# Turning the attention probabilities of a window pair: eight transposes in place of 32 products with a unit matrix

## The chip, the cores and the metric

The kernel runs on one core of a Trainium2 chip. The metric is the device time of one execution in microseconds (us), the median of several runs. The engines are called TensorE (PE in the rows; PEld is its loading of weights), VectorE (DVE), ScalarE (ACT), GpSimd (POOL) and SyncE (SP). TensorE's clock has two levels, 2.4 GHz (granted clock 1.0) and 1.2 GHz (0.5); a granted clock between them is a mean over a stretch.

## What is computed

A tower over 8 images of 56 x 56 tokens with 64 channels: patch embedding, two Swin blocks (7x7 window attention with 8 heads of 8, the second one on shifted windows, each followed by an MLP), attention over each whole image, a mixture of experts, an RWKV block and a routed MLP. The change touches the window attention alone:

```python
WS = 7; N = WS * WS; NH = 8; HD = 8; SCALE = HD ** (-0.5)
xw = _window_partition(h)                         # h: the normalised tokens; shifted in block 1
qkv = (xw @ p['qkv_w'].T + p['qkv_b']).reshape(B_, N, 3, NH, HD).transpose(2, 0, 3, 1, 4)
q, k, v = (qkv[0], qkv[1], qkv[2])
attn = jnp.einsum('bhnd,bhmd->bhnm', q * SCALE, k)
attn = attn + p['rpb'][rpi].transpose(2, 0, 1)[None]   # and the mask of shifted windows
attn = jax.nn.softmax(attn, axis=-1)
o = jnp.einsum('bhnm,bhmd->bhnd', attn, v).transpose(0, 2, 1, 3).reshape(B_, N, C)
o = o @ p['proj_w'].T + p['proj_b']
```

## The kernel before

All numbers are f32. The partitions hold 64 channels of images 0 to 3 in their lower half and the same channels of images 4 to 7 in their upper half, so that most matmuls work on 64 rows and 64 columns of the array, four of them side by side. The window attention, function `window_attention(b, res, y, base)`, runs once for each of the two blocks. It goes over 32 chunks (`CHUNKS`). A chunk is a row of 8 windows in each half; it is worked off as 4 pairs (`PPC`) of windows `u` = 0, 1, in both halves at once. Nothing is a loop of the machine here: every instruction of the 128 pairs stands in the program, one after the other, for each engine.

The work on pair `p` passes through the engines in this order:

- `score(p)`, TensorE: 8 products of the queries (masked to heads 0 to 3 or 4 to 7, index `e`) with the keys, spread over 4 heads (`k`), into `S`. The queries of a window are the rows, 8 heads x 49 keys are the columns.
- `add_bias(p)` and `maximum(p)`, VectorE: adds the table of positions (`bias`, loaded from `rpb`) into `scores`, and takes the maximum per row and head into `stat`.
- `shift(p)`, GpSimd: subtracts the maximum.
- `expo(p)`, ScalarE: the exponential, into `probs`, where each head has 64 columns, 49 of them used.
- `turn(p)`, TensorE: turns the probabilities so that the keys become the rows. Before, these are 32 products of a head's probabilities with a 49 x 49 unit matrix (window `u`, `k`, half `r`, group of heads `e`), into `T`.
- `evacuate(p)`, ScalarE: copies `T` to `probsT`.
- `weigh(p)`, TensorE: 32 products of `probsT` with the values and with ones (for the denominators), into `O`.

Once a chunk, TensorE also does `keys_queries(c + 1)` (L330), `values(c + 1)` (L344) and `project(c - 2)` (L404), all through the bank pair `G`; VectorE spreads the keys (L555), copies the values (L566), `O` (L588) and the projection (L594); ScalarE makes the masked queries (L440) and the reciprocals of the denominators (L461, L466); GpSimd stages a chunk (L487), normalises (L500) and adds the residual (L505).

The order on TensorE is written out: in step `p` it does `score(p)`, then the step's part of the chunk's work, then `turn(p - 2)`, then `weigh(p - 3)`. ScalarE does `expo(p - 1)`, then `evacuate(p - 2)`. `turn` waits for its exponential and for the evacuation of the pair before; `weigh` waits for its evacuation.

```python
for p in range(PAIRS + 3):
    c, j = divmod(p, PPC)
    if p < PAIRS:
        score(p)
    if j == 0 and c + 1 < CHUNKS:
        keys_queries(c + 1)
    if j == 2 and c >= 2:
        project(c - 2)
    if j == 3 and c + 1 < CHUNKS:
        values(c + 1)
    if 0 <= p - 2 < PAIRS:
        turn(p - 2)
    if p >= 3:
        weigh(p - 3)
```

Of the kernel before, what the change touches and what calls it, by code (L numbers as in the profile page):

```python
# [9 lines left out]
C = 64  # L10
# [5 lines left out]
WIN = WS * WS  # L16
STRIP = WS * SIDE
# [3 lines left out]
HEADS, HD = 8, 8  # L21
# [42 lines left out]
def build(nc, dram, out):  # L64
# [9 lines left out]
    ACT = mybir.ActivationFunctionType  # L74
# [185 lines left out]
    def half(s):  # L260

        return slice(s * C, (s + 1) * C)

    def window_attention(b, res, y, base):

        name = f"wa{b}"
        with phase() as ctx:
# [6 lines left out]
            qm = sb("qm", [128, 2, 2, NW, C])  # L274
# [5 lines left out]
            scores = sb("scores", [128, 3, 2, HEADS * WIN])  # L280
            stat = sb("stat", [128, 3, 2 * HEADS])
            probs = sb("probs", [128, 2, 2, HEADS, C])
            probsT = sb("probsT", [128, 2, 2, STRIP])
            osum = sb("osum", [128, 2, STRIP])
            logs = sb("logs", [128, 2, STRIP])
            rec = sb("rec", [128, 2, STRIP])
# [17 lines left out]
            def win_cols(w):  # L304
                return slice(w * WIN, (w + 1) * WIN)
# [9 lines left out]
            def _(pe):  # L315
# [32 lines left out]
                def score(p):  # L348

                    c, j = divmod(p, PPC)  # L350
                    if j == 0:
                        pe.wait_ge(kexp_made, 4 * (c + 1))
                        pe.wait_ge(qm_made, 2 * (c + 1))
                    if p:
                        pe.wait_ge(biased, p)
                    for e in range(2):
                        for u in range(2):
                            for s in range(2):
                                w = 2 * j + u
                                mm = pe.matmul(S[half(s ^ u), u, e * 4 * WIN:(e + 1) * 4 * WIN], qm[half(s), c % 2, e, w, :],  # L360
                                               kexp[half(s), c % 2, :, win_cols(w)], start=True, stop=True)
                    mm.then_inc(scored, 1)

                def turn(p):

                    pe.wait_ge(exped, p + 1)
                    if p:
                        pe.wait_ge(evacuated, p)
                    for u in range(2):
                        for k in range(4):  # L370
                            for r in range(2):
                                for e in range(2):
                                    mm = pe.matmul(T[half(e), r, win_cols(u * 4 + k)],  # L373
                                                   probs[r * C:r * C + WIN, p % 2, u, e * 4 + k, :],
                                                   base("ident", r * C, WIN, r * C, r * C + WIN), start=True, stop=True)
                    mm.then_inc(turned, 1)

                def weigh(p):

                    c, j = divmod(p, PPC)  # L380
                    pe.wait_ge(evacuated, p + 1)
                    if j == 0:
                        pe.wait_ge(vexp_made, 2 * (c + 1))
                        if c:
                            pe.wait_ge(o_out, c)
                    for u in range(2):
                        w = 2 * j + u
                        for k in range(4):
                            for s in range(2):
                                for e in range(2):  # L390
                                    mm = pe.matmul(O[half(e ^ s), s, win_cols(w)], vexp[half(e), c % 2, s, w, k, :],  # L391
                                                   probsT[half(e), p % 2, s ^ u, win_cols(u * 4 + k)],
                                                   start=(k == 0), stop=(k == 3))
                    mm.then_inc(weighed, 1)

# [33 lines left out]
            def _(act):  # L429
# [20 lines left out]
                def evacuate(p):  # L450
                    act.wait_ge(turned, p + 1)
                    if p >= 2:
                        act.wait_ge(weighed, p - 1)
                    act.activation(probsT[:, p % 2, :, :], T[:, :, 0:STRIP], ACT.Copy).then_inc(evacuated, 1)  # L454

                def denominators(c):

# [1463 lines left out]
def lay_out(i):  # L1921
# [17 lines left out]
    rpi = rel[0] * (2 * WS - 1) + rel[1]  # L1939
# [11 lines left out]
    for b in range(2):  # L1951
        wq, wk, wv = (i["L0_tok_qkv_w"][b, n * C:(n + 1) * C].T for n in range(3))
        bq, bk, bv = (halves(i["L0_tok_qkv_b"][b, n * C:(n + 1) * C]) for n in range(3))
        swin.append(pack(SWIN, wq=bd(wq), wk=bd(wk), wv=np.concatenate([wv, wv]), wp=np.concatenate([swap(i["L0_tok_proj_w"][b].T, s) for s in range(2)], 1),
                         bq=bq, bk=bk, bv=np.stack([swap(bv[0:C], s) for s in range(2)], 1),
                         bp=halves(i["L0_tok_proj_b"][b]), kmask=kmask, qmask=qmask, is_o=1.0 - is_den, is_den=is_den))
        up, down = groups_of_hidden(i["L0_tok_w1"][b].T, i["L0_tok_w2"][b].T)
        mlps.append(pack(MLP, w1=up, w2=down, b1=i["L0_tok_b1"][b].reshape(2, 128).T, b2=halves(i["L0_tok_b2"][b])))
        t = i["L0_tok_rpb"][b][rpi].transpose(0, 2, 1).reshape(WIN, HEADS * WIN)
        r = np.zeros((128, HEADS * WIN), np.float32)  # L1960
        r[0:WIN] = t
        r[64:64 + WIN] = t
        rpbs.append(r)
# [57 lines left out]
```

## Time and profile before

| | us |
|---|---|
| median of 3 runs | 5747.68 (5747.0 to 5751.72) |
| the profiled execution | 5783.23 |
| its span in the trace | 5781.4 |
| of it, window attention of block 0 and block 1 | 625.0 and 618.0 |
| TensorE busy | 4808.4 (83%) |
| VectorE busy | 3696.4 (64%) |
| ScalarE busy | 2720.4 (47%) |
| GpSimd busy | 1067.3 (18%) |

A view by groups gives for each line and operation the count, the busy time, the mean time of one, and the idle time of the engine just before them with what ended it. "issue" there means that the engine waited for nothing that the profile shows. An f32 matmul leaves two records of matmul and two of weight load; the end of a matmul record is modelled and holds the time through the array, so neighbours overlap. A busy share of TensorE near 80% therefore doesn't say how near it is to its peak. A timeline row merges like instructions that follow each other without a gap and gives start, length and count.

### The profile page before, as it was taken

To read this page: it belongs to the slowest core of one execution; us is meant where nothing else is said; L and a number is where in the kernel's file an instruction comes from. 1 tells how busy PE (TensorE), PEld (TensorE's weight loads), DVE (VectorE), ACT (ScalarE), POOL (GpSimd) and SP (SyncE) were. 2 spreads that over 40 slices of the span, in tenths; PEclk is the share of its full clock that TensorE was granted. 3 is DMA by queue.
4 is the path that set the end of the run, shared out by engine and by line. 5 is a ranking of instruction groups with operands and counts; after the bars stand their busy time and mean duration, and the time that the engine had idled before them with its cause. 6 is when DMAs were issued, how large, how long until landed. Compare 5 with 4: busy or idle time off the path is not lost. (4 is left out here: it accounts for less than half of the span.)

```text
span 5781.4 us, 165787 instructions
## 1 busy us (share of the span) xinstructions
PE 4808.4 (83%) x67264; PEld 2504.2 (43%) x67264; DVE 3696.4 (64%) x6313; ACT 2720.4 (47%) x4340; POOL 1067.3 (18%) x948
## 2 busy tenths in 40 slices
PE   8777778777778799999999999869999995322987
PEld 3566653566653244444444444334444442111333
DVE  7666663666653655555555555357888878898753
ACT  6455566555556333333333333434444465222665
POOL 0444421344431000000000000000000002332630
PEclk9999999999999899999999999979999997665999
DMA  0000000000000000000000000000000000000001
GB/s 15 7 4 4 4 3 2 10 4 5 4 3 2 2 1 1 1 2 1 2 1 1 1 1 2 1 2 15 0 0 0 0 0 2 0 0 0 2 16 44
DMA packets 2861, 24.28 MB, mean 4 GB/s; under 512 B 258, under 2 KB 1282, under 8 KB 1794
## 3 DMA queue, kind: packets, MB, share of 16 engines
q1 hardware_dynamic: 2306, 15.81, 0.7%
q8 instruction: 479, 7.85, 0.6%
q14 instruction: 76, 0.62, 0.0%
HBM read 9.39 MB, written 6.42 MB: 3 GB/s over the span
## 5 line engine op out<-in xcount | busy, mean ns | idle before, releaser
L999 DVE TENSOR_REDUCE att_stat<-att_P 128x1 f32<-128x448 f32 (+1 forms) x1400 | 808.7, 619 | 667.7 <-PE att_P L814 667.5
L920 ACT ACTIVATE att_probs<-att_S 128x896 f32<-128x896 f32 (+1 forms) x700 | 641.6, 917 | 1115.3 <-PE att_S L839 1115.3
L814 PE MATMUL att_P<-Y,att_zr 64*64 64x448 f32 x5488 | 695.8, 544 | 26.4 <-DVE att_stat L999 26.4
L852 PE MATMUL att_U<-att_probs,att_xt 64*64 64x448 f32 x5488 | 706.4, 537 | 0.3 <-ACT att_probs L920 0.3
L839 PE MATMUL att_S<-att_zq,Y 64*64 64x448 f32 x5488 | 691.4, 544 | 10.8 <-ACT att_probs L920 9.9
L493 POOL TENSOR_TENSOR wa_scores<-wa_scores,wa_stat 128x784 f32<-128x784 f32 x256 | 384.4, 1502 | 687.0 <-DVE wa_stat L581 686.9
L577 DVE TENSOR_TENSOR wa_scores<-wa_S,wa_bias 128x784 f32<-128x784 f32 x256 | 248.9, 972 | 385.2 <-PE wa_S L360 385.0
L391 PE MATMUL wa_O<-wa_probsT,wa_vexp 64*64 64x49 f32 x16384 | 341.0, 223 | 113.8 <-issue 113.5
L454 ACT ACTIVATE wa_probsT<-wa_T 128x784 f32<-128x784 f32 x256 | 210.6, 823 | 464.9 <-PE wa_T L373 464.6
L373 PE MATMUL wa_T<-c_base,wa_probs 49*64 49x49 f32 x16384 | 350.4, 222 | 90.2 <-issue 88.5
L1287 PE MATMUL moe_H<-moe_ys,c_moe 64*128 64x392 f32 x2048 | 423.0, 504 | 0.0
L1296 PE MATMUL moe_O<-moe_g,c_moe 128*64 128x392 f32 x2048 | 393.4, 505 | 0.0
L373 PEld LDWEIGHTS wa_T<-c_base,wa_probs 49*64 49x64 f32 x16384 | 320.5, 137 | 163.2 <-issue 131.6
L814 PEld LDWEIGHTS att_P<-Y,att_zr 64*64 64x64 f32 x5488 | 243.3, 134 | 321.7 <-issue 288.3
L852 PEld LDWEIGHTS att_U<-att_probs,att_xt 64*64 64x64 f32 x5488 | 251.8, 133 | 282.3 <-issue 259.1
L391 PEld LDWEIGHTS wa_O<-wa_probsT,wa_vexp 64*64 64x64 f32 x16384 | 304.1, 138 | 127.7 <-issue 127.4
L1461 PE MATMUL mix_OP<-mix_mixed,c_mix 128*128 128x392 f32 x64 | 53.5, 940 | 364.2 <-DVEq L1571 364.2
L839 PEld LDWEIGHTS att_S<-att_zq,Y 64*64 64x64 f32 x5488 | 207.9, 131 | 324.2 <-ACT att_probs L920 197.9
L1338 ACT ACTIVATE moe_gate<-moe_G 128x392 f32<-128x392 f32 x256 | 127.3, 497 | 416.9 <-DVE moe_term L1372 352.7
L1361 DVE TENSOR_SCALAR moe_g<-moe_H,c_moe 128x392 f32<-128x392 f32 x512 | 295.3, 618 | 27.6 <-PE moe_H L1287 27.2
L360 PE MATMUL wa_S<-wa_kexp,wa_qm 64*64 64x196 f32 x4096 | 262.6, 346 | 45.4 <-issue 40.6
L447 ACT ACTIVATE wa_probs<-wa_scores 128x784 f32<-128x784 f32 x256 | 223.7, 874 | 122.8 <-POOL wa_scores L493 120.8
(300 smaller groups left out, 7937.4 us busy)
## 6 DMA issues: line engine op xcount, KB each, us to landing
out<-X SPq DMA_DIRECT2D x1, 6272.0 KB, 16.2
c_rt<-in_routed SPq DMA_DIRECT2D x1, 2290.0 KB
c_moe<-in_moe SPq DMA_DIRECT2D x1, 2060.0 KB
Y<-in_patches SPq DMA_DIRECT2D x1, 1568.0 KB, 6.7
wa_kexp<-in_masks SPq DMA_DIRECT2D x1, 588.0 KB, 4.9
c_wa<-in_swin SPq DMA_DIRECT2D x2, 230.5 KB
c_base<-in_base SPq DMA_DIRECT2D x1, 456.0 KB, 3.1
wa_bias<-in_rpb SPq DMA_DIRECT2D x2, 196.0 KB
```

What stands on the lines that cost most here:

```text
L360: mm = pe.matmul(S[half(s ^ u), u, e * 4 * WIN:(e + 1) * 4 * WIN], qm[half(s), c % 2, e, w, :], kexp[half(s), c % 2, :, win_cols(w)], star ...
L373: mm = pe.matmul(T[half(e), r, win_cols(u * 4 + k)], probs[r * C:r * C + WIN, p % 2, u, e * 4 + k, :], base("ident", r * C, WIN, r * C, r ...
L391: mm = pe.matmul(O[half(e ^ s), s, win_cols(w)], vexp[half(e), c % 2, s, w, k, :], probsT[half(e), p % 2, s ^ u, win_cols(u * 4 + k)], sta ...
L493: pool.tensor_tensor(tile, tile, stat[:, p % 3, :].unsqueeze(2).broadcast_to([128, 2 * HEADS, WIN]), ALU.subtract).then_inc(shifted, 1)
L814: mm = pe.matmul(rate_bank(n, s)[c:c + C], zr[half(s), j % 2, m * 128 + c:m * 128 + c + C], y[half(s), j * TOK + kg * QB:j * TOK + (kg + 1 ...
L839: mm = pe.matmul(S[c:c + C, s, 0:QB], y[half(s), j * TOK + kt * 128 + c:j * TOK + kt * 128 + c + C], zq[half(s), g % 2, :], start=True, st ...
L852: mm = pe.matmul(U[half(s), c // C, 0:QB], xt[c:c + C, j % 2, kt, half(s)], probs[c:c + C, k % 3, s, :], start=(kt == 0), stop=(kt == KEY_ ...
L920: act.activation(probs[0:w, k % 3, :, :], S[0:w, :, 0:QB], ACT.Exp).then_inc(exped, 1)
L999: dve.tensor_reduce(stat[0:w, i % 2, s, kg:kg + 1], rate_bank(n, s)[0:w], AX, ALU.max).then_inc(maxed, 1)
L1287: pe.matmul(H[:, q * 2 + s, 0:STRIP], part("w1", e * HID + q * 128, 128, s * C, s * C + C), ys[half(s), p, :], start=True, stop=True).then ...
L1296: pe.matmul(O[half(s), e % 2, 0:STRIP], part("w2", e * 128 + q * C, C), g[:, e % 2, q * 2 + s, :], start=(q == 0), stop=(q == 1)).then_inc ...
L1361: dve.tensor_scalar(g[:, e % 2, q * 2 + 1, :], H[:, q * 2 + 1, 0:STRIP], part("b1", e * 2 + q, 1), 0.0, ALU.add, ALU.max).then_inc(relu_d, 1)
```

## The change

The 32 products of a turn become 8 transposes. One takes two heads of a window in both halves, as a block of 128 x 128 (rows: half and query; columns: head of the pair and key), and turns it whole. For that, the two heads side by side must be `k` of group `e` = 0 and `k` of group `e` = 1; so `score` writes its result with the heads in that order, with a stride, and the position table is permuted in the same way on the host. `T` now holds for window `u` eight blocks of 64 columns, one for each `k` and half, of which 49 are used; the evacuation gathers them into `probsT[:, p % 2, u, h, :]`, with `h` = 2 `k` + half, and `weigh` reads the block it needs from there. The waits and the order of the steps are as they were.

```diff
@@ -280,7 +280,7 @@
             scores = sb("scores", [128, 3, 2, HEADS * WIN])
             stat = sb("stat", [128, 3, 2 * HEADS])
             probs = sb("probs", [128, 2, 2, HEADS, C])
-            probsT = sb("probsT", [128, 2, 2, STRIP])
+            probsT = sb("probsT", [128, 2, 2, HEADS, WIN])
             osum = sb("osum", [128, 2, STRIP])
             logs = sb("logs", [128, 2, STRIP])
             rec = sb("rec", [128, 2, STRIP])
@@ -357,7 +357,8 @@
                         for u in range(2):
                             for s in range(2):
                                 w = 2 * j + u
-                                mm = pe.matmul(S[half(s ^ u), u, e * 4 * WIN:(e + 1) * 4 * WIN], qm[half(s), c % 2, e, w, :],
+                                out = S[half(s ^ u), u, 0:STRIP].rearrange("p (k e m) -> p e k m", k=4, e=2)
+                                mm = pe.matmul(out[:, e], qm[half(s), c % 2, e, w, :],
                                                kexp[half(s), c % 2, :, win_cols(w)], start=True, stop=True)
                     mm.then_inc(scored, 1)
 
@@ -368,11 +369,8 @@
                         pe.wait_ge(evacuated, p)
                     for u in range(2):
                         for k in range(4):
-                            for r in range(2):
-                                for e in range(2):
-                                    mm = pe.matmul(T[half(e), r, win_cols(u * 4 + k)],
-                                                   probs[r * C:r * C + WIN, p % 2, u, e * 4 + k, :],
-                                                   base("ident", r * C, WIN, r * C, r * C + WIN), start=True, stop=True)
+                            mm = pe.transpose(T[:, u, k * 128:(k + 1) * 128],
+                                              probs[:, p % 2, u, 2 * k:2 * k + 2, :].rearrange("p e m -> p (e m)"), base("ident"))
                     mm.then_inc(turned, 1)
 
                 def weigh(p):
@@ -389,7 +387,7 @@
                             for s in range(2):
                                 for e in range(2):
                                     mm = pe.matmul(O[half(e ^ s), s, win_cols(w)], vexp[half(e), c % 2, s, w, k, :],
-                                                   probsT[half(e), p % 2, s ^ u, win_cols(u * 4 + k)],
+                                                   probsT[half(e), p % 2, u, 2 * k + (s ^ u), :],
                                                    start=(k == 0), stop=(k == 3))
                     mm.then_inc(weighed, 1)
 
@@ -451,7 +449,8 @@
                     act.wait_ge(turned, p + 1)
                     if p >= 2:
                         act.wait_ge(weighed, p - 1)
-                    act.activation(probsT[:, p % 2, :, :], T[:, :, 0:STRIP], ACT.Copy).then_inc(evacuated, 1)
+                    act.activation(probsT[:, p % 2, :, :, :], T[:, :, :].rearrange("p u (h q) -> p u h q", h=HEADS)[:, :, :, 0:WIN],
+                                   ACT.Copy).then_inc(evacuated, 1)
 
                 def denominators(c):
 
@@ -1956,7 +1955,7 @@
                          bp=halves(i["L0_tok_proj_b"][b]), kmask=kmask, qmask=qmask, is_o=1.0 - is_den, is_den=is_den))
         up, down = groups_of_hidden(i["L0_tok_w1"][b].T, i["L0_tok_w2"][b].T)
         mlps.append(pack(MLP, w1=up, w2=down, b1=i["L0_tok_b1"][b].reshape(2, 128).T, b2=halves(i["L0_tok_b2"][b])))
-        t = i["L0_tok_rpb"][b][rpi].transpose(0, 2, 1).reshape(WIN, HEADS * WIN)
+        t = i["L0_tok_rpb"][b][rpi].transpose(0, 2, 1)[:, [k + 4 * e for k in range(4) for e in range(2)]].reshape(WIN, HEADS * WIN)
         r = np.zeros((128, HEADS * WIN), np.float32)
         r[0:WIN] = t
         r[64:64 + WIN] = t
```

On TensorE, steps 4 to 6 of block 0 (`wa0`; S: score, G: keys and queries, T: turn, O: weigh) stand in this order before; a row counts matmuls, not records:

```order
L360 MATMUL wa_S<-wa_kexp,wa_qm 64x196 [waits wa0_biased,wa0_qm_made,wa0_kexp_made]
L360 MATMUL wa_S<-wa_kexp,wa_qm 64x196 x7
L330 MATMUL wa_G<-wa_yw,c_wa 64x392 [waits wa0_vexp_made,ln_pe_inverted]
L330 MATMUL wa_G<-wa_yw,c_wa 64x392 x3
L373 MATMUL wa_T<-c_base,wa_probs 64x49 [waits wa0_evacuated,wa0_exped]
L373 MATMUL wa_T<-c_base,wa_probs 64x49 x31
L391 MATMUL wa_O<-wa_probsT,wa_vexp 64x49 [waits wa0_evacuated]
L391 MATMUL wa_O<-wa_probsT,wa_vexp 64x49 x31
L360 MATMUL wa_S<-wa_kexp,wa_qm 64x196 [waits wa0_biased]
L360 MATMUL wa_S<-wa_kexp,wa_qm 64x196 x7
```

The same place with the change:

```order
L361 MATMUL wa_S<-wa_kexp,wa_qm 64x4x49 [waits wa0_biased,wa0_qm_made,wa0_kexp_made]
L361 MATMUL wa_S<-wa_kexp,wa_qm 64x4x49 x7
L330 MATMUL wa_G<-wa_yw,c_wa 64x392 [waits wa0_vexp_made,ln_pe_inverted]
L330 MATMUL wa_G<-wa_yw,c_wa 64x392 x3
L372 MATMUL wa_T<-c_base,wa_probs 128x128 [waits wa0_evacuated,wa0_exped]
L372 MATMUL wa_T<-c_base,wa_probs 128x128 x7
L389 MATMUL wa_O<-wa_probsT,wa_vexp 64x49 [waits wa0_evacuated]
L389 MATMUL wa_O<-wa_probsT,wa_vexp 64x49 x31
L361 MATMUL wa_S<-wa_kexp,wa_qm 64x4x49 [waits wa0_biased]
L361 MATMUL wa_S<-wa_kexp,wa_qm 64x4x49 x7
```

Nothing moved: the turn's 32 rows of 64x49 became 8 of 128x128, score's output has three dimensions, and every wait stands where it stood.

## Rows read from the trace of the kernel before

**Rows 1.** The page: each engine's busy us, share of the span and instructions.
```profile
PE 4808.4 (83%) x67264; PEld 2504.2 (43%) x67264; DVE 3696.4 (64%) x6313; ACT 2720.4 (47%) x4340; POOL 1067.3 (18%) x948
```

**Rows 2.** Stretches: us; busy (records) of PE, PEld, DVE, ACT, POOL; clock; DMA.
```profile
169.60:794.60 625.00, 478.14 (x20421) 402.49 (x20417) 388.05 (x503) 325.31 (x406) 288.94 (x217) 0.96 0.02 4
1063.90:1681.90 618.00, 477.64 (x20453) 401.84 (x20451) 387.60 (x503) 325.06 (x406) 289.98 (x217) 0.96 0.02 4
...
300.00:700.00 400.00, 307.62 (x13066) 258.61 (x13060) 246.63 (x321) 209.14 (x261) 186.16 (x140) 0.96 0.02 4
```

**Rows 3.** Groups of TensorE's lines, 300 to 700 us: count, busy, mean ns, idle before.
```profile
L373 PE MATMUL wa_T<-c_base,wa_probs 49*64 49x49 f32 x5124 | 111.2, 221 | 29.2 <-issue 29.1
L391 PE MATMUL wa_O<-wa_probsT,wa_vexp 64*64 64x49 f32 x5120 | 107.6, 224 | 34.7 <-issue 34.7
L360 PE MATMUL wa_S<-wa_kexp,wa_qm 64*64 64x196 f32 x1294 | 83.7, 345 | 15.6 <-issue 15.5
...
L344 PE MATMUL wa_G<-c_wa,wa_yw 64*64 64x32 f32 x1280 | 25.1, 218 | 10.5 <-issue 10.5
```

**Rows 4.** Timeline of TensorE, 416 to 421 us: start, length, what, count, [idle before].
```profile
416.71 0.67 PE L344 MATMUL wa_G<-c_wa,wa_yw 64*64 64x32 f32 x32 [1.26 <-issue]
417.20 1.13 PE L373 MATMUL wa_T<-c_base,wa_probs 49*64 49x49 f32 x64
418.15 0.65 PE L391 MATMUL wa_O<-wa_probsT,wa_vexp 64*64 64x49 f32 x31
420.48 0.72 PE L391 MATMUL wa_O<-wa_probsT,wa_vexp 64*64 64x49 f32 x33 [1.68 <-issue]
```

**Rows 5.** DMA queues, 300 to 700 us: packets, MB, share of 16 engines.
```profile
q8 instruction: 103, 1.69, 1.8%
```

**Rows 6.** Timeline of TensorE at two places between 407 and 415 us.
```profile
407.02 0.90 PE L360 MATMUL wa_S<-wa_kexp,wa_qm 64*64 64x196 f32 x15
407.70 1.14 PE L373 MATMUL wa_T<-c_base,wa_probs 49*64 49x49 f32 x63
408.62 0.22 PE L391 MATMUL wa_O<-wa_probsT,wa_vexp 64*64 64x49 f32 x1
...
411.27 0.88 PE L404 MATMUL wa_G<-wa_osb,c_wa 128*64 128x392 f32 x4
412.08 1.27 PE L373 MATMUL wa_T<-c_base,wa_probs 49*64 49x49 f32 x61
413.17 0.22 PE L391 MATMUL wa_O<-wa_probsT,wa_vexp 64*64 64x49 f32 x1
...
414.10 0.34 PE L360 MATMUL wa_S<-wa_kexp,wa_qm 64*64 64x196 f32 x1
```

**Rows 7.** Image attention: timeline around line 826; line 801's records.
```profile
2243.07 0.93 PE L852 MATMUL att_U<-att_probs,att_xt 64*64 64x448 f32 x8
2243.93 1.11 PE L826 MATMUL att_A<-c_base,att_negmax 128*128 128x128 f32 x8
2244.97 0.61 PE L839 MATMUL att_S<-att_zq,Y 64*64 64x448 f32 x4
...
L801 PEld LDWEIGHTS att_A<-c_base,Y x100: 108/140/231, 1946.7 to 3299.8; 128*128 128x128 f32 x96, 128*64 128x64 f32 x4
L801 PE MATMUL att_A<-c_base,Y x100: 272/273/473, 1946.7 to 3299.8; 128*128 128x128 f32 x96, 128*64 128x128 f32 x4
```

**Rows 8.** Timeline of the other engines, 410 to 415.7 us.
```profile
411.17 0.97 DVE L577 TENSOR_TENSOR wa_scores<-wa_S,wa_bias 128x784 f32<-128x784 f32 x1
...
413.46 0.82 ACT L454 ACTIVATE wa_probsT<-wa_T 128x784 f32<-128x784 f32 x1 [0.99 <-PE wa_T L373]
...
414.76 0.87 ACT L447 ACTIVATE wa_probs<-wa_scores 128x784 f32<-128x784 f32 x1 [0.48 <-POOL wa_scores L493]
```

**Rows 9.** Stretches of the gate, columns as in rows 2: line 1094's, line 1215's.
```profile
3786.00:3830.00 44.00, 42.80 (x189) 23.17 (x188) 7.43 (x33) 15.70 (x32) 0.00 (x0) 0.98 0.00 0
3890.00:3918.00 28.00, 26.15 (x128) 19.70 (x128) 8.08 (x32) 15.90 (x32) 0.00 (x0) 0.50 0.00 0
```

## The prediction

> **What bounds the kernel now.** I first read the page for the engines' shares, then the two stretches that the change touches. TensorE is the busiest engine, 83% of a span of 5781.4 us [rows 1]. The window attention of the two blocks takes 625.0 and 618.0 us of it, 1243 us together, with a granted clock of 0.96 [rows 2]. A block has 32 chunks, so a chunk takes 19.5 and 19.3 us; I use 19.4. Nothing outside these stretches changes.
>
> Next I took 400 us out of the middle of the first stretch. Line 391 has 5120 records there, at 256 in a chunk, so these are 20 chunks of 20.0 us. No engine but TensorE comes near that: VectorE is busy 246.6/20 = 12.3 us in a chunk, ScalarE 10.5, GpSimd 9.3 [rows 2]. The groups of TensorE's lines then show what TensorE waits for: almost never a semaphore, but "issue", time in which it waited for nothing that the profile shows: 29.1, 34.7, 15.5 and 10.5 us on the turn, the weighing, the scores and the values, 90 us in all or 4.5 us a chunk [rows 3]. The timeline shows where that idle time sits: in the middle of a run of like matmuls with no wait between them, in row L344 at 416.71 us (1.26 us of it) and again in row L391 at 420.48 us (1.68 us) [rows 4]. From the one stop to the next TensorE issued 32 + 64 + 31 matmuls with as many weight loads, 254 instructions. The last view names the cause: in the same 400 us queue 8, of kind "instruction", moved 103 packets, 1.69 MB, so 16.4 KB each [rows 5]. TensorE had 13066 + 13060 = 26126 records [rows 2], and 26126/256 = 102. So one packet of 16 KB comes for every 256 instructions, TensorE stops at its edge until it has come, and 400/103 = 3.88 us pass from packet to packet. **The window attention is paced by the fetch of TensorE's own instructions**, not by what the matmuls stream.
>
> **What the change removes.** The turn of one pair is 32 products now. Each is two matmul records and two weight loads: 5124 records in 20 chunks are 256 a chunk, 64 a pair [rows 3]. They become 8 transposes. Line 801 already transposes f32 tiles of 128x128, 100 of them (25 key tiles, 4 images), and has 100 matmul records and 100 loads: one of each per transpose [rows 7]. So a pair's turn falls from 128 instructions to 16. A chunk now has 2 x (256 turn + 256 weigh + 64 score + 8 keys and queries + 64 values + 4 projection) = 1304 instructions; with 32 matmul records of turn it has 856, a third less. 1304/256 = 5.1 packets become 856/256 = 3.34, and at 3.88 us each the fetch needs 13.0 us a chunk in place of 19.8.
>
> **What TensorE then has to stream.** From one group's start to the next, where no stop lies in it [rows 4, 6]: score 0.68 us (407.02 to 407.70), turn 0.92 (407.70 to 408.62), weigh 0.93 (413.17 to 414.10), keys and queries 1.31 (no clean row: four rounds of 392 columns, at f32's two cycles a column and 2.4 GHz), projection 0.81 (411.27 to 412.08), values 0.98 (twice the 0.49 from 416.71 to 417.20). A chunk is 4 x (0.68 + 0.92 + 0.93) + 1.31 + 0.81 + 0.98 = 13.2 us. The other 6.2 of 19.4 us are the stops (4.5), and 1.7 us in which the array fills again after a stop or runs at the lower clock.
>
> **What the eight transposes cost.** 64 small records share the array four at a time; a transpose has it alone. The nearest row is line 826, eight full-array f32 matmuls of which six have 128 columns and two have 64, between groups in 64*64 tiles. From its start to the next group's start 2243.93 to 2244.97 = 1.04 us pass, the way out of the mode included [rows 7]. Two more times 64 columns at 2 x 64/2.4 GHz = 0.053 us make 1.14 (the score's four rounds of 196 columns come to 0.65 by this rate, and took 0.68). The way in: the projection, in 128*64 tiles between groups in 64*64, took 0.81 us for two rounds of 392 columns, 0.65 by the same rate, so that both its changes together cost 0.16 us; I take 0.10 for the way in. Turn is then 1.24 us in place of 0.92. From below, eight steps with no change of mode would be 8 x 0.107 = 0.86; from above, eight whole records of line 801 with no overlap, 8 x 0.273 = 2.2 us [rows 7]. I take 1.24, since line 826 has the same length and the same kind of neighbours. That is 4 x 0.32 = +1.28 us a chunk: 14.5 us of streaming.
>
> **What is moved or only reshaped costs nothing.** Score writes its two groups of heads with a stride of 98 instead of side by side; its records, columns and banks stay, and its VectorE reader sees the same 784 elements. The evacuation reads 16 pieces of 49 with gaps instead of one run of 392 in each bank: as many elements, and the exponential beside it, which writes such pieces with gaps, takes 0.87 us against 0.82 [rows 8]. If it lost those 0.05 us, ScalarE would go from 10.5 to 10.7 us a chunk, under TensorE's time. Semaphores, queues and the order of the groups stay. The position table is only permuted on the host.
>
> **What stops are left.** 256 instructions in 3.88 us is the limit, and the mean is now 256 in 14.5/3.34 = 4.3 us, but they aren't spread evenly. The densest run is weigh (128 instructions), score (32) and 96 of the 128 of values: 0.93 + 0.68 + 0.73 = 2.3 us. A packet whose edges fall just so still stops for 3.9 - 2.3 = 1.6 us; edges that fall elsewhere give none. One block of a chunk holds that run, whole or in part, so I put 0.8 us a chunk, with 0 and 1.6 as ends.
>
> The Trainium skill bears on this in "Advanced Engine Details and Errata", section ISA Cache: lines of 16 KB or 256 instructions, "Only 2 cache lines!", yet 128 KB on TensorE. The 16 KB packets agree. Two lines would leave uneven stretches their stops, as above; eight lines used ahead would level them out, and the stops left would be 0 (the first rival).
>
> **The sum.** 14.5 + 0.8 for stops left + 0.5 of refills and low clock (a third of the 1.7, as most stops go and the lower clock stays) = 15.8 us a chunk. 19.4 - 15.8 = 3.6, times 64 chunks = 230 us. The profiled execution took 5783.2 us, the median of the runs is 5747.7, 0.6% less; I subtract from the median: **5518 us**. If all of these 35 us lay in the fetch-paced stretches, the gain would be 35 us smaller, which the upper end takes in.
>
> **Is a wait late next?** A pair's softmax: a score is 0.90 us long [rows 6]; then add, from 411.17, maximum, shift and exponential, which ends at 414.76 + 0.87 = 415.63, 4.46 us later [rows 8]; 5.4 us in all. Turn wants it two iterations on. The two shortest in a row after the change (pair 1 at 0.68 + 1.24 + 0.93 = 2.85, pair 2 with the projection 3.66) plus the score make 7.2 us, so 1.7 us are spare. But evacuation stands behind the next exponential on ScalarE and turn waits for it too: 5.4 + 0.8 = 6.2 of 7.2; two of the keys' passes on VectorE or the queries' two on ScalarE, about 1.3 us each way for two passes of 392 columns (half of the add's 784 in 0.97 each, and an overhead), make it 7.5, 0.3 late.
>
> **Rivals.**
> 1. Fetching levels out and nothing else waits: 14.5 us a chunk, 4.9 x 64 = 314 less, 5434 us. For it: the mean of 4.3 us lies over 3.88. Against it: the dense run. 10%.
> 2. Waits take the place of the stops: each of four pairs loses 0.3 us by the line above, and the one in which ScalarE also makes the denominators 0.7 more, 15.8 + 1.9 = 17.7 a chunk, 1.7 x 64 = 109 less, 5639 us. For it: ScalarE's fixed order, and stops that today hide such waits. Against it: only two of four pairs carry keys or queries. 20%.
> 3. The other side: the clock. TensorE stands at its lower level, 1.2 GHz, for more of the stage, because nearly a third of its time is transposes. At a mean granted clock g the chunk is 14.5/g + 0.8; that passes 19.4 at g = 0.78, against 0.96 now. At 0.70 it is 21.5 us, 2.1 x 64 = 134 more, 5882 us. Against it: the gate's first stretch, where the 128 transposes of line 1094 take turns with other matmuls, has 0.98. For it: the stretch of line 1215, nothing but 128 transposes, has 0.50 [rows 9]. 6%.
> 4. The change doesn't do what it says: the stops come after so much time and not after so many instructions, and stay 4.5 us a chunk. Then only the dearer turn counts, 1.28 x 64 = 82 more, 5830 us. Against it: 102 blocks and 103 packets. 3%.
>
> On rival 3 the Trainium skill speaks in "TensorE: Matmul & The Clock Gate", Part 4: a transpose "doesn't count as PE-busy the same way", so that the full clock isn't engaged for it. By that rule g falls; the gate's first stretch at 0.98 speaks against it, and the one at 0.50 fits it without showing it.
>
> **How the numbers follow.** The forecast, 15.2 to 16.4 us a chunk (5479 to 5556 us), has 58%; the rivals 10, 20, 6 and 3%; 3% are left for a mixture that ends within 0.2%, about what a measurement of this kernel tells from no change. Faster 88%, same 3%, slower 9%. The range from 5430 to 5660 us holds the forecast, rival 1, and rival 2, alone or with part of the 35 us above.
>
> **What would show it.** In the profile after: turn with 8 records a pair, 0.11 us apart, 1.2 us in all; about (5.1 - 3.34) x 64 = 113 fewer instruction packets over the two stretches; "issue" on TensorE's lines under 1.5 us a chunk; the stretches near 506 us each; VectorE's share there up from 62% to about 77%. I am wrong if packets fall and the stretches don't, if the granted clock there is under 0.9, or if turn's or weigh's idle time names the exponential or the evacuation.

## The result, and the profile after

| | before | changed |
|---|---|---|
| median, us | 5748.5 (5747.0 to 5751.72, 4 runs) | 5477.01 (5474.41 to 5479.44, 4 runs) |
| ratio | | 0.9527, 95% interval 0.951 to 0.9543 |
| the profiled execution, us | 5783.23 | 5477.01 |
| span in the trace, us | 5781.4 | 5475.2 |
| the two stretches of window attention, us | 625.0, 618.0 | 468.5, 468.3 |

The changed kernel is 271.5 us faster (4.7%). In the traces, where the saving is 306.2 us (5781.4 - 5475.2), the two stretches account for all of it: 1243.0 - 936.8 = 306.2 us. Why the traces show 35 us more than the medians stands at the end of the part on the prediction.

The page's row of engine times after the change, to be held beside [rows 1]:

```profile
PE 4754.3 (87%) x52928; PEld 2402.7 (44%) x52928; DVE 3685.5 (67%) x6313; ACT 2712.5 (50%) x4340; POOL 1068.2 (20%) x948
```

TensorE has 67264 - 52928 = 14336 records of each kind fewer, which is 56 a pair for 256 pairs. The other engines have as many as before.

The stretches, in the columns of [rows 2]; the third holds 20 chunks:

```profile
170.90:639.40 468.50, 449.25 (x13397) 351.54 (x13394) 383.26 (x503) 320.23 (x406) 289.42 (x217) 1.00 0.02 4
906.40:1374.70 468.30, 448.37 (x13397) 350.94 (x13394) 383.19 (x503) 320.39 (x406) 289.41 (x217) 1.00 0.02 4
300.00:596.80 296.80, 285.62 (x8586) 224.04 (x8580) 242.66 (x321) 205.52 (x261) 187.15 (x141) 1.00 0.02 4
```

The granted clock went up from 0.96 to 1.00, and VectorE is now busy for 383/468 = 82% of the stage. The groups of TensorE's lines in the third stretch, beside [rows 3] (line 373 is 372 now, 391 is 389, 360 is 361, 404 is 402):

```profile
L389 PE MATMUL wa_O<-wa_probsT,wa_vexp 64*64 64x49 f32 x5128 | 92.5, 220 | 0.0
L372 PE MATMUL wa_T<-c_base,wa_probs 128*128 128x128 f32 x640 | 87.5, 279 | 0.0
L361 PE MATMUL wa_S<-wa_kexp,wa_qm 64*64 64x196 f32 x1296 | 69.8, 328 | 0.1
...
L344 PE MATMUL wa_G<-c_wa,wa_yw 64*64 64x32 f32 x1280 | 21.7, 217 | 0.0
L402 PE MATMUL wa_G<-wa_osb,c_wa 128*64 128x392 f32 x80 | 17.6, 511 | 11.1 <-issue 11.1
```

The turn has 640 records in 20 chunks, 8 a pair. The idle time of 90 us in front of four lines is 0.1 us. What is left stands in front of one line, the projection: 11.1 us in 20 chunks, 0.55 us each. Before, it had 0.9 us there:

```profile
L404 PE MATMUL wa_G<-wa_osb,c_wa 128*64 128x392 f32 x80 | 18.4, 516 | 0.9 <-issue 0.7
```

The instruction packets in that stretch, beside [rows 5]:

```profile
q8 instruction: 68, 1.11, 1.5%
```

17166 records/256 = 67 blocks and 68 packets, so one packet still belongs to 256 instructions. But they come 296.8/68 = 4.36 us apart where it was 3.88: TensorE no longer asks for them as fast as they can come.

The timeline of TensorE over one chunk, beside [rows 4, 6]:

```profile
400.63 1.08 PE L344 MATMUL wa_G<-c_wa,wa_yw 64*64 64x32 f32 x64
401.64 1.17 PE L372 MATMUL wa_T<-c_base,wa_probs 128*128 128x128 f32 x8
402.74 1.15 PE L389 MATMUL wa_O<-wa_probsT,wa_vexp 64*64 64x49 f32 x64
403.71 0.86 PE L361 MATMUL wa_S<-wa_kexp,wa_qm 64*64 64x196 f32 x16
404.39 1.48 PE L330 MATMUL wa_G<-wa_yw,c_wa 64*64 64x392 f32 x8
405.80 1.09 PE L372 MATMUL wa_T<-c_base,wa_probs 128*128 128x128 f32 x8
...
407.79 0.86 PE L361 MATMUL wa_S<-wa_kexp,wa_qm 64*64 64x196 f32 x16
408.58 1.09 PE L372 MATMUL wa_T<-c_base,wa_probs 128*128 128x128 f32 x8
...
410.57 0.86 PE L361 MATMUL wa_S<-wa_kexp,wa_qm 64*64 64x196 f32 x16
411.99 0.88 PE L402 MATMUL wa_G<-wa_osb,c_wa 128*64 128x392 f32 x4 [0.55 <-issue]
412.80 1.09 PE L372 MATMUL wa_T<-c_base,wa_probs 128*128 128x128 f32 x8
413.82 1.15 PE L389 MATMUL wa_O<-wa_probsT,wa_vexp 64*64 64x49 f32 x64
414.79 0.53 PE L361 MATMUL wa_S<-wa_kexp,wa_qm 64*64 64x196 f32 x8
```

Every row is a whole group now, with no stop in it (the last one is cut off by the end of the window). From the score at 399.95 (not shown) to the one at 414.79 a chunk takes 14.84 us. A turn takes 412.80 to 413.82 = 1.02 us. And the projection starts 411.99 - 410.57 = 1.42 us after its score, where a group that may start at once starts after 0.79 (407.79 to 408.58), so 0.63 us are a wait. The row of VectorE at that place tells why:

```profile
410.62 1.27 DVE L554 TENSOR_SCALAR wa_kexp<-wa_G,c_wa,wa_biask 128x392 f32<-128x392 f32 x2
```

The second half of the keys' four passes ends at 410.62 + 1.27 = 411.89 us, and these passes read the bank into which the projection writes: `project` waits for `kexp_made`. The projection starts 0.10 us later. The view calls the wait "issue", so it doesn't name the releaser itself; but in all 57 chunks looked at in the two stretches the projection starts 0.10 to 0.15 us after the keys' last pass. The other engine that it waits for, GpSimd's `normed`, is done over 1.7 us before it each time. In the trace of the second experiment below the view names the keys once.

### The profile page after: what moved, and what is told of

It is laid out like the page before. It is cut to its first block and busy times, and to the rows that moved or that the text cites. A ratio compares the mean times of both kernels' runs of the same rounds, so it can differ in the third digit from the quotient of the medians.

```text
span 5475.2 us, 137115 instructions
## 1 busy us (share of the span) xinstructions
PE 4754.3 (87%) x52928; PEld 2402.7 (44%) x52928; DVE 3685.5 (67%) x6313; ACT 2712.5 (50%) x4340; POOL 1068.2 (20%) x948
## 5 line engine op out<-in xcount | busy, mean ns | idle before, releaser
L389 PE MATMUL wa_O<-wa_probsT,wa_vexp 64*64 64x49 f32 x16384 | 297.0, 221 | 0.9 <-issue 0.4
L372 PE MATMUL wa_T<-c_base,wa_probs 128*128 128x128 f32 x2048 | 280.0, 280 | 5.7 <-ACT wa_probsT L452 5.6
L389 PEld LDWEIGHTS wa_O<-wa_probsT,wa_vexp 64*64 64x64 f32 x16384 | 264.3, 135 | 45.7 <-issue 45.6
L1341 ACT ACTIVATE moe_g<-moe_H,c_moe 128x392 f32<-128x392 f32 x512 | 271.8, 586 | 2.0 <-PE moe_H L1286 1.9
L372 PEld LDWEIGHTS wa_T<-c_base,wa_probs 128*128 128x128 f32 x2048 | 219.6, 141 | 101.9 <-issue 91.5
```

Of the source, the lines that this page charges most:

```text
L372: mm = pe.transpose(T[:, u, k * 128:(k + 1) * 128], probs[:, p % 2, u, 2 * k:2 * k + 2, :].rearrange("p e m -> p (e m)"), base("ident"))
L1341: act.activation(g[:, e % 2, q * 2, :], H[:, q * 2, 0:STRIP], ACT.Relu, bias=part("b1", e * 2 + q, 1)).then_inc(relu_a, 1)
```

## The experiments

The theory: the kernel before is paced by the fetch of TensorE's instructions, the changed one by what TensorE streams. Its rival: the stops lie beside the work, and the gain is due to the shape of the matmuls, the layout or the clock. Runs of one group share a chip and its runs of the kernel before; the chips differ, so ratios are given. A number of the shape "14.84 us a chunk" is the mean time from one `add_bias` to that of the next chunk in a trace.

**1 and 2. Less to stream, as many instructions.** In both kernels each score product covers two heads instead of four. In the kernel before:

```diff
-mm = pe.matmul(S[half(s ^ u), u, e * 4 * WIN:(e + 1) * 4 * WIN], qm[half(s), c % 2, e, w, :],
-               kexp[half(s), c % 2, :, win_cols(w)], start=True, stop=True)
+mm = pe.matmul(S[half(s ^ u), u, e * 4 * WIN:e * 4 * WIN + 2 * WIN], qm[half(s), c % 2, e, w, :],
+               kexp[half(s), c % 2, 0:2, win_cols(w)], start=True, stop=True)
```

> The kernel before, with each score product made for two of its four heads only (98 of 196 columns; the other columns of the score bank keep what was written there once at the start, so the output is not the reference's). The instruction count stays, the streaming falls: by the f32 rate four rounds a pair lose 2 x 98/2.4 GHz = 0.082 us each, 0.33 us a pair, 84 us over 256 pairs. Theory of the fetch (the stage is paced by one 16 KB packet per 256 instructions of TensorE): no change, 5730 to 5750 us, with more idle time in the stops. Theory of the stream (the stops lie beside the work and what is streamed sets the pace): 84 us less, 5664 us.

Measured: 5778.2 us, the kernel before on this chip 5775.06, ratio 1.0006 (0.9993 to 1.0019). Nothing came of a cut of 84 us. The trace, 300 to 700 us, shows where it went, lines 373 and 391 and the packets:

```profile
L373 PE MATMUL wa_T<-c_base,wa_probs 49*64 49x49 f32 x5345 | 118.7, 226 | 39.1 <-issue 38.9
L391 PE MATMUL wa_O<-wa_probsT,wa_vexp 64*64 64x49 f32 x5316 | 112.0, 225 | 39.8 <-issue 39.8
...
q8 instruction: 106, 1.74, 1.9%
```

The idle time before the two lines went from 29.1 and 34.7 us [rows 3] to 38.9 and 39.8, and the packets still come 400/106 = 3.8 us apart. The stops took up what the scores gave back. One thing else differs: the granted clock was 0.95 and 0.90 in the two stretches of this trace, against 0.96 and 0.96 before. By the trace's times of packets, the lower clock doesn't account for the result: where the clock was full, packets came 3.73 us apart here and 3.77 us in run 3 on the same chip, a difference of 0.04 us, where 84 us less over 320 packets would be 0.26. The stream theory falls for the kernel before.

> The changed kernel with the same half of the scores left out (output not the reference's). Fetch theory: the changed kernel is no longer paced by packets (856 instructions a chunk, 13.0 us at 3.88 us a packet, against 14.85 us measured), so the same cut now shows: 14.85 - 1.32 = 13.5 us a chunk, 84 us less, 5393 us, and still few stops. Rival, that a wait of the softmax chain or the order on ScalarE sets the pace after the change: the cut is lost, 5460 to 5477 us.

Measured: 5443.67 us, ratio 0.9426 (0.941 to 0.9442) to 5775.06. Against the 5477 to 5479 us of the changed kernel (run 9 below) that is 35 us less, 14.27 us a chunk. So the same cut does show here, but 35 of 84 us of it: neither expectation was right. Two rows of TensorE over 300 to 600 us, line 361 being the score and 402 the projection:

```profile
L361 PE MATMUL wa_S<-wa_kexp,wa_qm 64*64 64x98 f32 x1344 | 47.0, 247 | 0.8 <-issue 0.8
...
L402 PE MATMUL wa_G<-wa_osb,c_wa 128*64 128x392 f32 x84 | 18.5, 510 | 17.1 <-issue 16.2 <-DVE wa_kexp L557 0.9
```

The idle time before the projection grew from 0.55 to 17.1/21 = 0.8 us a chunk, and for one of the 21 chunks the view names the keys, "DVE wa_kexp L557". In the step with the projection TensorE waits for VectorE, and a shorter score makes the wait longer. By the starts of the groups, a score gives back 0.33 us where keys, values or a turn follow it, and 0.04 where the projection does (1.37 us after its score, 1.41 before): 1.03 us a chunk. Of that 14.84 - 14.27 = 0.57 arrive. The rest went to stops that are back in the middle of like matmuls, before the scores, the values and the weighing, with a few short waits. The streaming sets the pace of three steps in four, VectorE that of the fourth.

**3. The layout without the transposes.** The new order of heads, the strided scores and the gathering evacuation, but with the 32 small products:

```diff
-mm = pe.transpose(T[:, u, k * 128:(k + 1) * 128], ...)
+for r in range(2):
+    for e in range(2):
+        mm = pe.matmul(T[half(e), r, (u * 4 + k) * C:(u * 4 + k) * C + WIN],
+                       probs[r * C:r * C + WIN, p % 2, u, 2 * k + e, :],
+                       base("ident", r * C, WIN, r * C, r * C + WIN), start=True, stop=True)
```

> The new order of heads, the strided score output and the gathering evacuation, but with the 32 small products of before (they write blocks of 64 columns, row halves in different banks). If layout costs nothing: as before, 5748 us within 10. If the strides cost what the exponential's do beside the copy, 0.05 us a pair on ScalarE: still 5748, as ScalarE isn't late. If a strided matmul output were slower: score groups over 0.68 us, and up to 5790 us.

Measured: 5775.05 us, ratio 1.0002 (0.9992 to 1.0012). The evacuation takes 825 ns in that trace and took 823:

```profile
L455 ACT ACTIVATE wa_probsT<-wa_T 128x784 f32<-128x784 f32 x82 | 67.6, 825 | 147.4 <-PE wa_T L374 147.3
```

In this kernel the layout costs nothing and brings nothing. As run 1 shows, the fetch could hide a small cost in streaming here; but in the changed kernel too the evacuation takes 819 ns and a score leads to the keys after 0.68 us (403.71 to 404.39), as before.

**4. Full-array products in place of transposes.**

```diff
-mm = pe.transpose(T[:, u, k * 128:(k + 1) * 128],
-                  probs[:, p % 2, u, 2 * k:2 * k + 2, :].rearrange("p e m -> p (e m)"), base("ident"))
+mm = pe.matmul(T[:, u, k * 128:(k + 1) * 128],
+               probs[:, p % 2, u, 2 * k:2 * k + 2, :].rearrange("p e m -> p (e m)"), base("ident"),
+               start=True, stop=True)
```

> The changed kernel with eight full-array products with the unit matrix in place of the eight true transposes: two records and two weight loads each, so 32 instructions a pair in place of 16 and eight more records of 0.107 us. 920 instructions a chunk need 3.6 packets, 13.9 us: not the pace. Streaming theory: +0.86 us a pair, 18.3 us a chunk, 220 us more, 5697 us. If batching into the full array alone were the gain and the record count didn't matter: 5477 us. If the fetch came back: over 5750 us.

Measured: 5680.04 us, ratio 0.9832 (0.9816 to 0.9849), 17.98 us a chunk. The group of the turn, 20 chunks:

```profile
L372 PE MATMUL wa_T<-c_base,wa_probs 128*128 128x128 f32 x1281 | 164.5, 281 | 0.0
```

1281 records, 16 a pair, and no idle time before them. Batching 32 products into 8 gave 95 us of the gain on this chip (5775 to 5680) by taking away 96 of 128 instructions of a turn; that a true transpose passes once gave the other 201 us (5680 to 5479, the latter on another chip). This part is streaming. The timeline over a step with the projection:

```profile
406.15 0.86 PE L361 MATMUL wa_S<-wa_kexp,wa_qm 64*64 64x196 f32 x16
406.94 0.88 PE L403 MATMUL wa_G<-wa_osb,c_wa 128*64 128x392 f32 x4
407.75 2.05 PE L372 MATMUL wa_T<-c_base,wa_probs 128*128 128x128 f32 x16
409.73 1.15 PE L390 MATMUL wa_O<-wa_probsT,wa_vexp 64*64 64x49 f32 x64
```

A turn takes 409.73 - 407.75 = 1.98 us in place of 1.02, 0.96 more where 0.86 was expected, and the projection starts 0.79 us after its score: its wait of 0.63 us is gone, as VectorE has more time. 4 x 0.96 - 0.63 = 3.2 us a chunk; measured are 17.98 - 14.84 = 3.14.

**5 and 6. More instructions in the changed kernel.** Products of one column, ahead of the transposes of each turn, 14 or 28 of them; the transposes overwrite what they leave:

```diff
+for n in range(14):
+    s = n % 2
+    pe.matmul(T[s * C:s * C + 1, s, 500:501], base("ident", s * C, 1, s * C, s * C + C),
+              base("ident", s * C, 1, s * C, s * C + C), start=True, stop=True)
```

> The changed kernel with 14 products of one column with a stationary of one column in each turn, ahead of its transposes (their outputs are overwritten by these). That is 56 more instructions a pair, 224 a chunk, 1080 in all: 4.22 packets a chunk. Fetch theory: at 3.8 us a packet the fetch allows 16.0 us a chunk; the stream of 14.85 us grows by 14 small products (at most the 0.0146 us a record of the small products of before, 28 matmul records: 0.4 us a pair, 16.5 us a chunk), so both lie close together, stops come back in some blocks, and the time is 5550 to 5600 us. Stream theory alone: 5477 plus at most 105 us, with no stops in the middle of a run.

> The same with 28 products of one column: 112 more instructions a pair, exactly as many per chunk (1304) as the kernel before. Fetch theory: 5.1 packets a chunk at 3.75 to 3.88 us are 19.1 to 19.8 us, so the whole gain goes: 5740 to 5790 us, and stops stand 256 instructions apart again. Stream theory: only the array time of 56 small records a pair, at most 0.8 us, 3.3 us a chunk: up to 5685 us, and no stops.

Measured: 5598.43 us with 14, ratio 0.9683 (0.9668 to 0.9698), and 5796.81 us with 28, ratio 1.0038 (1.0024 to 1.0052) to the 5780.53 of the kernel before on that chip. With the instruction count of the kernel before, the changed kernel has its time. The chunks are 16.80 and 19.87 us. The pads take 0.42 and 0.77 us in a turn by the starts of their neighbours, about the 0.4 and 0.8 us allowed. With 14, that makes at most 14.84 + 4 x 0.42 = 16.5 us, and stops in the middle of like matmuls are back. With 28, streaming alone would be at most 14.84 + 4 x 0.77 = 17.9 us; the other 2 us come with the fetch. The trace with 28, 300 to 700 us, shows the stops again, 1.3 us a chunk in the pads (line 372), the weighing and the values, the granted clock is 0.96 as in the kernel before, and it is 400/102 = 3.92 us from packet to packet:

```profile
L393 PE MATMUL wa_O<-wa_probsT,wa_vexp 64*64 64x49 f32 x5115 | 102.2, 229 | 6.9 <-issue 6.7
...
L372 PE MATMUL wa_T<-c_base 64*1 64x1 f32 x4424 | 69.6, 160 | 15.3 <-issue 15.1
...
L344 PE MATMUL wa_G<-c_wa,wa_yw 64*64 64x32 f32 x1280 | 24.7, 218 | 3.7 <-issue 3.7
...
q8 instruction: 102, 1.67, 1.8%
```

Run 6 alone is no clean proof, since most of the added time could be the pads' own; so the pads went into the kernel before as well.

**8. The 14 pads in the kernel before**, at the same place in its turn.

> The kernel before with the same 14 products of one column in each turn, ahead of the 32 small ones: 56 more instructions a pair, 1304 + 224 = 1528 a chunk, 5.97 packets in place of 5.09. Fetch theory: 0.875 packets more at 3.87 us, 3.4 us a chunk, 217 us more: about 5975 us beside a kernel before of 5750 to 5780 us, ratio 1.037. Stream theory: the pads cost 0.42 us a turn in array time (measured in the changed kernel with 14 pads), and the stops of today, 4.5 us a chunk, lie beside it or hide it: 0 to 108 us more, ratio 1.000 to 1.019.

Measured: 6012.33 us against 5765.72, ratio 1.0424 (1.0408 to 1.044), 247 us more. That is over twice the 108 us that the pads could cost by their own time. Stretch and packets, 300 to 700 us:

```profile
300.00:700.00 400.00, 324.13 (x12929) 255.69 (x12931) 208.13 (x272) 176.48 (x220) 157.02 (x119) 0.87 0.02 4
...
q8 instruction: 102, 1.67, 1.7%
```

25860 records (26126 before, [rows 2]) and 102 packets in 400 us: TensorE gets through just as many instructions in that time as without the pads, and so through fewer chunks. The fetch theory expected 217; packets 3.92 us apart instead of 3.88 make it 5.97 x 3.92 - 5.09 x 3.88 = 3.65 us a chunk or 234. The granted clock, 0.87 in this stretch, has a part in it. By the trace's times of packets, they came 3.72 us apart at the full clock and 4.27 us where over 2 us of an interval were at the lower one; that was so for 113 packets, against 25 in the kernel before (3.80 and 4.50 us). At the full clock alone (5.97 x 3.72 - 5.09 x 3.80) x 64 = 183 us are left, an estimate, still well over the 108.

**What the packets' own times show.** The views above only count packets; the trace also has the time of each one and of each instruction. In the two stretches of the kernel before, TensorE stands still for over 0.15 us in the middle of a group of like matmuls 254 times. 252 of these stops lie whole multiples of 256 of its instructions apart within their stretch. Such a stop ends 1.38 us after a packet has landed (1.13 to 1.61), the next packet starts 1.3 us after that (1.03 to 1.94), and it takes 1.13 us: 3.8 us for a block. Runs 1, 3, 5, 6 and 8 have the same three times within 0.1 us. So the next block is asked for only when TensorE enters the one before it, one packet at a time, and the pace is that of this round, with the queue busy for 1.8% of 16 engines.

**7, 9 and 10. The wait that is left.** The projection goes behind the turn of its step:

```diff
-if j == 2 and c >= 2:
-    project(c - 2)
 if j == 3 and c + 1 < CHUNKS:
     values(c + 1)
 if 0 <= p - 2 < PAIRS:
     turn(p - 2)
+if j == 2 and c >= 2:
+    project(c - 2)
```

> The changed kernel with the projection of a chunk issued after the turn of its step instead of before it. In the profile after the change the projection starts 0.55 to 0.7 us after TensorE has run dry, once a chunk, right at the end of the keys' passes on VectorE (411.89 us, projection at 411.99). If that wait is the keys and the turn covers it: 0.55 to 0.65 us a chunk, 35 to 42 us less, 5435 to 5442 us. If the wait moves on to the turn (its exponential or evacuation is just as late): 5477 us within 5. If the strip's copy on VectorE comes too late for the values of the next step: 5477 to 5500 us.

Measured: 5454.53 us, ratio 0.9438 (0.9425 to 0.9451), 22 to 25 us under the changed kernel and not the 35 to 42 expected. The changed kernel hadn't run on that chip, so both ran again on one:

> The changed kernel itself, on the chip of the runs it is compared with. If the fetch sets the time of the kernel before and not that of the changed one, the changed one repeats its 5477 us within 10 whatever chip it is, and the ratio follows the kernel before (5748 to 5780 us): 0.948 to 0.953. If both depend on the chip alike: ratio 0.953, 5477 to 5508 us.

> The projection after the turn, beside the changed kernel on one chip. Chunks of 14.43 us in its first trace against 14.85: 0.42 x 64 = 27 us less than the changed kernel. If the gain of 0.6 us at the projection is real and a few stops take a third of it back: 24 to 30 us less. If the difference to 5477 us was the chip's: within 5 us of the changed kernel.

Measured: the changed kernel 5479.01 us, ratio 0.9503 (0.949 to 0.9516); with the late projection 5446.99 us, ratio 0.9445 (0.9432 to 0.9458), both to 5765.72. The late projection is 32 us faster than the changed kernel on the same chip (24 to 30 were expected), and the fastest version here whose output is the reference's. Rows of TensorE over 20 to 21 of its chunks:

```profile
L389 PE MATMUL wa_O<-wa_probsT,wa_vexp 64*64 64x49 f32 x5252 | 95.9, 220 | 1.1 <-issue 0.9
...
L344 PE MATMUL wa_G<-c_wa,wa_yw 64*64 64x32 f32 x1280 | 22.9, 217 | 0.6 <-issue 0.5
L402 PE MATMUL wa_G<-wa_osb,c_wa 128*64 128x392 f32 x84 | 18.5, 518 | 0.0
```

The 11.1 us before the projection are gone, and 1.4 us of stops before the weighing and the values are back: 14.44 us a chunk, 0.40 less where the wait was 0.63. The tighter stream runs into the fetch here and there.

## Why the prediction was right, and where it was off

It said 5518 us, 5430 to 5660, faster with 88%; measured were 5477.0. The saving was 271.5 us where 230 were forecast.

**The bound.** Right, and shown: less streaming at the same count changed nothing (run 1), more instructions cost at least one packet's time per 256 (run 8), and the stops of the kernel before lie 256 instructions apart and end with a packet.

**What the change removes.** Right. 8 records a pair, and 479 packets of queue 8 in the whole trace became 367, 112 fewer; 113 were forecast. The two page rows, of the kernel before (which the prediction did not use) and of the changed one:

```profile
q8 instruction: 479, 7.85, 0.6%
```
```profile
q8 instruction: 367, 6.01, 0.4%
```

**The transposes' cost.** Forecast 1.24 us a turn, measured 1.02 from its start to the next group's, and 0.11 more before it (a score leads to a turn after 0.79 us, it did after 0.68): 1.13. The way in was right where it occurs, but a score leads straight to a turn in one step of four only; after the projection the turn starts after 0.81 us as before. The part taken from line 826 was 1.14, 0.12 us too much; the group of eight true transposes is shorter than that of eight f32 records of products.

**The stops left.** This is the first step that failed: 0.8 us a chunk was put, 0 was measured, the lower end. The densest 256 instructions do need only 0.97 + 0.68 + 0.75 = 2.4 us, as reckoned, and a packet takes 3.9. What the reckoning left out is that TensorE takes instructions from a block, and so asks for the next one, before they run. In the first stretch of the changed kernel, with the edges where the stops of run 10 place them, the next packet starts up to 0.95 us before the first instruction of the block runs; after a stop, where nothing is taken ahead, it starts 1.03 us after it at the earliest. Counted from the instruction 64 before the edge, it never starts sooner than after 0.97 us, counted from 32 before it as early as after 0.12: so TensorE is about 64 ahead. Then 320 instructions have to run from the asking to the edge, and the densest such run is weigh 0.97, score 0.68, values 1.01, turn 1.02 and 16 of the next weigh 0.12: 3.8 us, just what a packet takes. That the runs with somewhat more instructions or less streaming (2, 5, 7 and 10) have stops again fits this margin. No run changed how far TensorE takes ahead, so that this alone removed the stops is worked out and not tested. The Trainium skill, "TensorE: Matmul & The Clock Gate", section Architectural detail: the array is 16× 32×32, not 1× 128×128, gives a queue depth of 64 for TensorE, which agrees. Of the two readings of ISA Cache that the prediction weighed, two lines or eight, the trace fits the skill's "Only 2 cache lines!" ("Advanced Engine Details and Errata"): a packet is asked for only when TensorE enters the block before it, in the changed kernel too, and never further ahead.

**Refills and the lower clock.** Second step: 0.5 us a chunk was kept, 0 was measured. Both went with the stops; the granted clock is 1.00 in both stretches.

**The wait that comes late next.** Third step, and it partly evens out the others: the prediction looked at the exponential and the evacuation, which are in time (idle time before the turn 0.0 us, before the weighing 0.0). What was late was the keys' passes on VectorE before the projection, 0.63 us a chunk, which it named only as a delay of the softmax. Run 4 (a longer turn) and runs 7 and 10 (a later projection) show this wait by taking it away. In sum: 14.2 us of streaming and 0.63 of waiting make 14.84, where 14.5 + 0.8 + 0.5 = 15.8 was forecast.

**The rivals.** The first one (5434 us) had the stops right and missed by 43 us. The wait alone is 0.63 x 64 = 40; that this comes so close is chance. The streaming was 0.3 us a chunk, 18 us, under its 14.5, and the first and last chunks take 13 us off (see the basis, below); the 35 us of the basis add about as much again. The second put waits before the turns, for ScalarE: there were none. One wait came, before the projection and for VectorE. The third, the clock: with 27% of TensorE's time in transposes (4 x 1.02 of 14.84 us) the granted clock is 1.00. The Trainium skill's rule that transposes don't engage the full clock ("TensorE: Matmul & The Clock Gate", Part 4) isn't borne out by this mixture; the stretch of nothing but transposes at 0.50 [rows 9] no run took up. The fourth, that stops don't go with the count, fell with runs 1 and 8.

**The basis.** The profiled execution of the kernel before lay 35 us over its median, that of the changed one at its median. In the traces the saving is 306 us, in the runs 271.5. Outside the two stretches both traces take 4538.4 us (5781.4 - 1243.0 and 5475.2 - 936.8), so the 35 us that the prediction set aside did belong to the stage that waits for packets. A smaller slip: 19.4 us is a stretch divided by 32, with its thinner first and last chunks, while 15.8 is a full chunk in the middle. After the change a full chunk takes 14.84 us and the stretch divided by 32 is 14.64, so this slip is 0.2 us a chunk, 13 us in all. In the traces the stage saved 306 us where 230 were forecast, 76 us more. The prediction took its saving straight off the median, and the medians save 35 us less than the traces. So that the time came out within 41 us is in part luck: these 35 us made up for nearly half of what the stage was misjudged by.

## What to carry to other kernels

Where a stretch of TensorE's work is written out and made of many small matmuls, hold its records (weight loads too) over 256 against the instruction packets of that stretch, and look for stops in the middle of like matmuls: if a packet comes every 3.8 to 3.9 us there, the number of instructions is the cost, and columns saved bring next to nothing (run 1). The cure is fewer, larger instructions, and a true transpose counts once where an f32 product counts twice, in instructions and in time. When such a bound goes, look at every wait that the stops hid: here it stood before the projection, where the prediction had not looked.

## What was not expected of the hardware

- The fetch sets a floor of one packet of 16 KB in about 3.8 to 3.9 us (3.88, 3.8, 3.92 and 3.92 us in the traces of the kernel before and runs 1, 6 and 8). At the full clock it is 3.72 to 3.82 us in these traces. It is a round of asking (1.3 us), moving (1.1) and taking up (1.4), one block at a time.
- The kernel that waits for packets differs between chips (medians 5748.5, 5765.7, 5775.1 and 5780.5 us), the one that doesn't hardly does (5477.0 and 5479.0 us in its two groups of runs).
- A product of one column with a stationary of one column, f32, costs 0.42/14 = 0.030 us in the array, far under the 0.06 us that its four instructions cost by the fetch (4 x 3.88/256).
- A group of eight f32 transposes of 128 x 128 between groups in 64*64 tiles takes 1.02 us to the start of the next group, and it starts 0.11 us later after a score than a group in 64*64 tiles does.
